# Output projection in three float16 passes for all but four heads, with the weights' high parts made in front of the loop

**Profile.** One profiled execution on the slowest core, in us unless ns is written; L12 is line 12 of the kernel. 1 busy time (PEld: TensorE's weight loads), 2 busy tenths in 40 slices (PEclk: granted clock), 3 DMA queues, 4 the chain that ended last, 5 costly groups with the idle time before them and its releaser, 6 DMA issues.

```text
span 731.8 us, 19410 instructions
## 1 busy us (share of the span) xinstructions
PE 706.4 (97%) x7862; PEld 532.4 (73%) x7862; DVE 599.3 (82%) x1288; ACT 527.1 (72%) x1060; POOL 42.5 (6%) x78
## 2 busy tenths in 40 slices
PE   8889999999999999999999999999999999987897
PEld 5547877787778777777777777777777777555696
DVE  5679989998999899989998999899989885249933
ACT  3547888888888888888888888888788889114321
POOL 1000000000000000000000000000020000113200
PEclk9999999999999999999999999999999999999989
DMA  6200170000000000000000000000000000100001
GB/s 159 86 32 1 37 227 34 2 21 15 33 3 16 18 34 2 13 22 34 2 8 27 34 2 6 29 34 2 2 2 1 2 3 2 32 1 1 1 1 27
DMA packets 9164, 18.40 MB, mean 25 GB/s; under 512 B 1003, under 2 KB 4595, under 8 KB 9076
## 3 DMA queue, kind: packets, MB, share of 16 engines
q1 hardware_dynamic: 8148, 17.00, 7.4%
q10 hardware_dynamic: 928, 0.15, 0.2%
HBM read 16.24 MB, written 0.46 MB: 23 GB/s over the span
## 4 chain that ended last, share of the span: by engine, by line
PE 63%; DVE 28%; ACT 3%; issue 2%; DMA 2%; POOL 0%; SPq 0%; DVEq 0%
DVE mx L1307 13%; DVE plo L1321 8%; PE bank L685 8%; PE bank L686 7%; PE bank L687 7%; PE bank L704 5%; PE bank L706 5%; PE bank L705 5%; PE bank L663 5%; PE bank L882 3%; PE bank L612 2%; PE bank L636 2%; DMA cf<-in_ctx 2%; PE bank L627 2%; PE bank L671 1%
## 5 line engine op out<-in xcount | busy, mean ns | idle before, releaser
L1118 ACT ACTIVATE prob<-bank 125x512 f32<-125x512 f32 (+1 forms) x384 | 209.8, 546 | 77.5 <-PE bank L687 74.6
L1321 DVE TENSOR_TENSOR plo<-prob,phi 125x512 f16<-125x512 f32 (+1 forms) x384 | 236.4, 620 | 32.2 <-ACT phi L1120 28.2
L1307 DVE TENSOR_REDUCE mx<-bank 128x1 f32<-128x500 f32 x336 | 216.8, 669 | 2.4 <-PE bank L663 2.1
L1120 ACT ACTIVATE phi<-bank 125x512 f16<-125x512 f32 (+1 forms) x384 | 209.3, 545 | 0.0
L704 PE MATMUL bank<-cs,phi 125*128 125x97 f16 x1344 | 205.5, 207 | 0.9 <-DVE plo L1321 0.9
L706 PE MATMUL bank<-cs,plo 125*128 125x97 f16 x1344 | 204.6, 206 | 0.0
L705 PE MATMUL bank<-cs,phi 125*128 125x96 f16 x1344 | 204.1, 206 | 0.0
L705 PEld LDWEIGHTS bank<-cs,phi 125*128 125x128 f16 x1344 | 130.7, 97 | 30.6
L704 PEld LDWEIGHTS bank<-cs,phi 125*128 125x128 f16 x1344 | 130.0, 97 | 28.9 <-DVE plo L1321 11.6
L685 PE MATMUL bank<-qhi,cT 97*125 97x512 f16 (+1 forms) x384 | 140.4, 366 | 0.7 <-ACT qhi L1044 0.5
L686 PE MATMUL bank<-qlo,cT 96*125 96x512 f16 (+1 forms) x384 | 135.9, 354 | 0.0
(11 more groups left out here) (234 smaller groups left out, 869.9 us busy)
## 6 DMA issues: line engine op xcount, KB each, us to landing
cf<-in_ctx SPq DMA_DIRECT2D x16, 562.5 KB
fc<-in_L_ffn_fc2s SPq DMA_DIRECT2D x1, 2048.0 KB, 19.6
wkv<-in_L_xattn_Wkv SPq DMA_DIRECT2D x2, 384.0 KB, 11.1
wq<-in_L_xattn_Wq SPq DMA_DIRECT2D x1, 512.0 KB, 4.8
wproj<-in_L_xattn_Wproj SPq DMA_DIRECT2D x1, 512.0 KB, 15.8
x1p<-x SPq DMA_DIRECT2D x2, 224.0 KB
out<-res SPq DMA_DIRECT2D x2, 224.0 KB, 2.7
xin<-in_x SPq DMA_DIRECT2D x1, 224.0 KB
```

The costliest lines, as they stand in the source:

```text
L1118: act.activation(prob[i % 3][:, 0:HW[g]], src, ACT.Exp).then_inc(prob_ready, 1)
L1120: act.activation(phi[i % 3][:, 0:HW[g]], src, ACT.Exp).then_inc(phi_ready, 1)
L1307: dve.tensor_reduce(mx[:, j // GROUPS, j % GROUPS:j % GROUPS + 1], mx_bank(b, j)[:, 0:GW], X, ALU.max).then_inc(mx_done, 1)
L1321: dve.tensor_tensor(plo[i % 3][:, 0:HW[g]], prob[i % 3][:, 0:HW[g]], phi[i % 3][:, 0:HW[g]], ALU.subtract).then_inc(plo_ready, 1)
```

**Old kernel.**

| what | value |
|---|---|
| median of three runs | 731.6 us (731.29 to 731.85) |
| the profiled execution, its own time | 733.55 us |
| its span | 731.8 us |
| busy share: PE, DVE, ACT, POOL | 97%, 82%, 72%, 6% |
| chain that ended last: PE, DVE, ACT | 63%, 28%, 3% |
| ACT copy cT<-bank, 96x1000 (L1044), mean | 1,009 ns |
| ACT split of context 1 in front of the loop | 44.55 to 45.71 us |

**Task.**

```python
q = (x @ Wq).reshape(b, lq, H, DK).transpose(0, 2, 1, 3)
kv = (y @ Wkv).reshape(b, lkv, 2, H, DK).transpose(2, 0, 3, 1, 4)
k, v = (kv[0], kv[1])
atten = jax.nn.softmax(jnp.einsum('bhid,bhjd->bhij', q, k) * SCALE, axis=-1)
res = jnp.einsum('bhij,bhjd->bhid', atten, v)
res = res.transpose(0, 2, 1, 3).reshape(b, lq, H * DK)
out = res @ Wproj + bproj
```

**Change tried.** Of 16 steps (two groups of eight, two heads each), steps 2 to 15 are done in float16: ScalarE writes the high part of oT for a step, VectorE the low part, into four buffers each that lie on tiles of the loop; TensorE adds Uhi x hi, Ulo x hi and Uhi x lo. The first four heads of the first group stay in float32. Uhi is made by four more ScalarE copies in front of the loop, Ulo by two VectorE subtractions in the last batch. The split of the experts' second bias (1 x 1024) moves from GpSimd to ScalarE, behind the high parts, and to VectorE, behind the selection masks.

```diff
...
         Mhi = sb("Mhi", [C, H, E], F16)
         Mlo = sb("Mlo", [C, H, E], F16)
         U = sb("U", [E, H, C])
+        Uhi = sb("Uhi", [E, H, C], F16)
 
 
         first_space = ExitStack()
...
         rden = early("rden", [P, HALF_TILES[0]])
         on = [early(f"on{g}", [P, HALF_TILES[g], E]) for g in range(2)]
 
+        Ulo = cf[0][0:E, :, :].rearrange("k j e -> k (j e)").bitcast(F16)[:, 0:H * C].rearrange("e (h c) -> e h c", c=C)
+
+        def two_parts(t):
+            return [t[:, a * ROWS:(a + 1) * ROWS].rearrange("e (b n) -> e b n", n=2 * N) for a in range(2)]
+
+        OHI = two_parts(cs[2][0:E, :, :, :].rearrange("e a j k -> e (a j k)"))
+        OHI += two_parts(cT[0][0:E, :, :, :].rearrange("e a j k -> e (a j k)"))
+        OLOW = two_parts(aT[0:E, :].bitcast(F16)) + two_parts(cs[1][0:E, :, :, :].rearrange("e a j k -> e (a j k)"))
         early_space.close()
         oT_space.close()
 
...
             "qhi_ready", "qlo_ready", "cshi_ready", "cslo_ready"))
 
         ones_ready = sem("ones_ready")
+        ulo_ready, ohi_ready, olow_ready, part_done, b2h_ready = (sem(n) for n in (
+            "ulo_ready", "ohi_ready", "olow_ready", "part_done", "b2h_ready"))
         bvb_ready = sem("bvb_ready")
         warm_ready = sem("warm_ready")
         mask_ready = sem("mask_ready")
...
         OLO = [YG + 6 + 3 * e for e in range(NE - 1)] + [YG + 5 + 3 * (NE - 1)]
         OUT_READY = [OLO[-1] + 1, OLO[-1] + 2]
 
+        PARTS = 4
+        PART16 = list(range(2, H))
+        Y_AT = [11, 13, 14]
         EARLY_GROUPS = 5
         SEARCH_GROUPS = [2, 2, 2, 2, 1, 1, 1]
         assert EARLY_GROUPS + sum(SEARCH_GROUPS) == 2 * NE
...
                 pool.wait_ge(f_pool, n)
                 pool.tensor_tensor(frs[:, tiles], fve[:, tiles], neghalf[0:CAP, tiles], ALU.pow).then_inc(f_pool, 1)
 
-            pool.wait_ge(ld_late, LD_LATE)
-            pool.tensor_copy(b2h[:, :, :], b2r[:, :, :]).then_inc(b2_ready, 1)
-            pool.wait_ge(b2_ready, 1)
-            pool.tensor_tensor(b2l[:, :, :], b2r[:, :, :], b2h[:, :, :], ALU.subtract).then_inc(b2_ready, 1)
             for g in range(2):
                 f_rstd(1 + 2 * g, AGGR3[g], slice(g * TT // 2, (g + 1) * TT // 2))
             f_rstd(5, AGGR4, slice(0, TT))
...
             pool.wait_ge(f_pool, 9)
             pool.tensor_tensor(ylo[:, :, :], y1[:, :, :], yhi[:, :, :], ALU.subtract).then_inc(f_pool, 1)
 
+
+        def part_of_oT(s):
+
+            g, k = divmod(s, H // 2)
+            return oT[:, g * B // 2:(g + 1) * B // 2, 2 * k * N:2 * (k + 1) * N]
 
         @blk.tensor
         def _(pe):
...
             pe.wait_ge(const_ready, CONSTS)
             pe.wait_ge(phi_ready, CHUNKS * B)
             prep("o0", B - 1)
-            pe.wait_ge(oT_ready, B)
             for g in range(2):
-                if g == 1:
-                    pe.wait_ge(oT_ready, 2 * B)
                 for k in range(H):
                     if g == 0 and k == H // 4:
                         prep("o1", B - 1)
                     if g == 1 and k == 4:
                         turn_y(0)
-                    ins = pe.matmul(bank[g][:, 0:HALF], U[:, k, :],
-                                    oT[:, g * B // 2:(g + 1) * B // 2, k * N:(k + 1) * N],
-                                    start=(k == 0), stop=(k == H - 1))
+                    s = g * H // 2 + k // 2
+                    if s not in PART16:
+                        ins = pe.matmul(bank[g][:, 0:HALF], U[:, k, :],
+                                        oT[:, g * B // 2:(g + 1) * B // 2, k * N:(k + 1) * N],
+                                        start=(k == 0), stop=(k == H - 1))
+                        continue
+                    r = PART16.index(s)
+                    if r == 0:
+                        pe.wait_ge(ulo_ready, 2)
+                    pe.wait_ge(olow_ready, r + 1)
+                    n = slice(k % 2 * N, (k % 2 + 1) * N)
+                    hi, lo = OHI[r % PARTS][:, :, n], OLOW[r % PARTS][:, :, n]
+                    pe.matmul(bank[g][:, 0:HALF], Uhi[:, k, :], hi, start=(k == 0), stop=False)
+                    pe.matmul(bank[g][:, 0:HALF], Ulo[:, k, :], hi, start=False, stop=False)
+                    ins = pe.matmul(bank[g][:, 0:HALF], Uhi[:, k, :], lo, start=False, stop=(k == H - 1))
+                    if k % 2 == 1 and k < H - 1:
+                        ins.then_inc(part_done, 1)
                 done(ins)
             turn_y(1)
 
...
                                         stop=(e == NE - 1 and part == 1), skip_group_check=True)
                 done(ins)
 
-            pe.wait_ge(b2_ready, 2)
+            pe.wait_ge(b2_ready, 1)
             hidden(0)
             for e in range(NE):
                 if e + 1 < NE:
...
 
             def make_u(g):
                 act.wait_ge(mu_full, g + 5)
-                copy(U[:, heads(g), :], bank[U_BANK[g % 2]][0:E, :].rearrange("p (a k) -> p a k", k=P)).then_inc(mu_ready, 1)
+                m = bank[U_BANK[g % 2]][0:E, :].rearrange("p (a k) -> p a k", k=P)
+                copy(U[:, heads(g), :], m)
+                copy(Uhi[:, heads(g), :], m).then_inc(mu_ready, 1)
 
             def split_context(b):
                 act.wait_ge(ld_ctx[b % 2], (b // 2 + 1) * 16)
...
                 copy(qhi[b // 2 % 2][E:E + 1, b % 2, g * HW[0]:g * HW[0] + HW[g]],
                      MX16[g][0:1, 0:HW[g]]).then_inc(mxT_ready, 1)
 
+            def high_part(s):
+
+                r = PART16.index(s)
+                if r >= PARTS:
+                    before = PART16[0:r - PARTS + 1]
+                    if before[-1] == H // 2 - 1:
+                        act.wait_ge(f_pe, 1)
+                    else:
+                        act.wait_ge(part_done, len([t for t in before if t != H // 2 - 1]))
+                copy(OHI[r % PARTS], part_of_oT(s)).then_inc(ohi_ready, 1)
+
             def half(b):
                 last = b == B - 1
                 for i in range(CHUNKS):
...
             prep("c0", 1)
             for b in range(B):
                 half(b)
+            act.wait_ge(oT_ready, B)
             prep("o0", B - 1)
+            for s in PART16[0:2]:
+                high_part(s)
             prep("o1", B - 1)
+            for s in PART16[2:]:
+                if s == H // 2:
+                    act.wait_ge(oT_ready, 2 * B)
+                high_part(s)
+            act.wait_ge(ld_late, LD_LATE)
+            copy(b2h[:, :, :], b2r[:, :, :]).then_inc(b2h_ready, 1)
 
 
             n = [0]
...
                 dve.tensor_tensor(on[g][:, :, :], o[:, 0:n, 0:E], bc(rden[:, 0:n], [P, n, E], 2),
                                   ALU.mult).then_inc(on_ready, 1)
 
+            def split_u(h):
+                dve.wait_ge(mu_ready, 8)
+                n = slice(h * H // 2, (h + 1) * H // 2)
+                dve.tensor_tensor(Ulo[:, n, :], U[:, n, :], Uhi[:, n, :], ALU.subtract).then_inc(ulo_ready, 1)
+
+            def low_part(s):
+
+                r = PART16.index(s)
+                dve.wait_ge(ohi_ready, r + 1)
+                dve.tensor_tensor(OLOW[r % PARTS], part_of_oT(s), OHI[r % PARTS], ALU.subtract).then_inc(olow_ready, 1)
+
             def half(b):
                 last = b == B - 1
                 j = 0
                 for i in range(CHUNKS):
+                    if last and i in (6, 13):
+                        split_u(i // 13)
                     if i + 1 < CHUNKS:
                         low_parts(b, i + 1)
                     elif not last:
...
                                            ALU.subtract, ALU.mult), at if j == tiles[-1] else None)
 
 
-            dve.wait_ge(oT_ready, 2 * B)
             dve.wait_ge(const_ready, CONSTS)
+            for s in range(PART16[0], Y_AT[0]):
+                low_part(s)
             for g in range(2):
                 tiles = range(4 * g, 4 * g + 4)
                 dve.wait_ge(f_pe, 1 + 2 * g)
                 done(dve.tensor_scalar(yT[:, g * HALF:(g + 1) * HALF], bank[g][:, 0:HALF], bpr[:, 0:1], None, ALU.add))
                 if g == 0:
+                    for s in range(Y_AT[0], Y_AT[1]):
+                        low_part(s)
                     dve.wait_ge(ld_late, LD_LATE)
                 dve.wait_ge(f_pe, 2 + 2 * g)
                 done(dve.tensor_tensor(x2[:, 4 * g:4 * g + 4, :],
                                        bank[2 + g][0:CAP, :].rearrange("p (a k) -> p a k", k=P),
                                        x1p[:, 4 * g:4 * g + 4, :], ALU.add))
+                if g == 0:
+                    for s in range(Y_AT[1], Y_AT[2]):
+                        low_part(s)
                 f_stats(x2, tiles, AGGR3[g])
+                if g == 0:
+                    for s in range(Y_AT[2], H):
+                        low_part(s)
                 dve.wait_ge(f_pool, 2 + 2 * g)
                 f_norm(xf, x2, tiles, NORM3[g])
             dve.wait_ge(f_pe, 5)
...
             done(dve.tensor_copy(sel[:, 0, :, :], mask[1]))
             settle()
```

(2 more changed lines are left out.)

**Effect.** New time over old: 0.9968, so close to no change.

| | before | changed |
|---|---|---|
| median of 18 runs each | 731.99 us (731.29 to 734.03) | 730.28 us (727.92 to 731.69) |
| ratio of the two | | 0.9968, 95% interval 0.9958 to 0.9977 |
| span of the profiled execution | 731.8 us | 729.5 us |
| PE, DVE, ACT busy | 97%, 82%, 72% | 96%, 84%, 74% |

A forecast was written before the change was run, and what follows sets the result against it. The prediction took TensorE's queue to set the end where the change acts, in the projection. From 731.6 us it took 5.0 for the passes and added 0.3, 1.0 and 0.1, giving 728.0 us, between 726.9 and 729.4.

The forecast's parts named there:

- TensorE sets the end in the projection, and the passes remove 5.0 us: Projection: TensorE's queue sets the end; 28 head products go from 0.753 to 0.57 us each, removing 5.0 us.
- The parts keep pace but for 0.3 us at the third float16 step: Projection: high and low parts barely keep pace with TensorE's 1.14 us per two heads; third step waits, 0.3 us lost.
- VectorE has little else to do in the projection: Projection: VectorE and ScalarE have little else to do while the chain of waits runs through the matmuls; no size given.
- The weights' low parts cost 1.0 us in the last batch: Last batch: 2 x 1.25 us enter VectorE's queue with 0.71 us free per period; TensorE delayed about 0.5 us each, 1.0 us.
- The bias's low part costs 0.1 us, the copies in front of the loop nothing: Bias's low part, about 1.2 us, goes into a 1.08 us wait: 0.1 us; added front copies fit in ScalarE's slack.
- The sum and the range: Whole kernel: 731.6 - 5.0 + 0.3 + 1.0 + 0.1 = 728.0 us, expected between 726.9 and 729.4 us.

**Why the prediction was right in its direction and its gain too large.**

The forecast was 728.0 us, between 726.9 and 729.4; the measured median is 730.28 us. The main cause of the measured gain is the three float16 passes: 28 head products go from 0.753 to 0.567 us each. With the passes alone and nothing to feed them, the stretch from the last batch's normalised sums to the second group's y fell from 26.19 to 21.03 us, by 5.16 us; with all heads put back to float32 it was 26.19 us again. The change keeps 2.8 us of that, because the making of the parts gives back 1.46 us in the projection and 0.9 us in the last batch.

- **TensorE sets the end in the projection, and the passes remove 5.0 us.** Right in the second half: 5.16 us, a float32 product at 0.753 us being 3.98 times a float16 pass of 0.189 us. The Trainium skill's "FP8 and Floating Point Precision", section "TensorE Precision Notes", has true float32 as four passes through the array; the trace agrees, by this 3.98. The first half failed. TensorE sets the end in the kernel before and with the passes alone, where the second group's y follows 0.39 us behind the start of the last pass. In the changed kernel the chain of waits leaves it at the third float16 step and runs from 633.11 us to that y through VectorE and GpSimd, without a matmul.
- **The parts keep pace but for 0.3 us at the third float16 step.** This is the term that was mis-sized: feeding cost 1.46 us. The rates were right: a low part takes VectorE 1.00 us against 1.13 us of passes. The wait at the third step was there too, 0.43 us. What was not seen is that its cause, ScalarE's copy of the last batch's second half in front of the third high part, leaves VectorE idle for 1.01 us and late from then on: it wins back only 0.13 us a step, and then the first group's y, residual and statistics come in between, so TensorE waits another 0.58 us near the end. Moving one high part ahead of that copy took 0.71 us off the stretch.
- **VectorE has little else to do in the projection.** This failed as well: the sum held no term for the first group's y, residual, statistics and normalisation, which stand among the low parts in VectorE's queue. In the changed kernel the last two low parts run beside GpSimd's reciprocal roots, which then take 0.98 and 1.73 us instead of 0.24 and 1.05; the normalisation is late and, standing in front of the second group's y on VectorE, delays that by 0.43 us. With the low parts moved ahead of the statistics GpSimd took 0.24 and 1.05 us, after 110 us of idleness. The Trainium skill's "SBUF — State Buffer", section "Who interferes with whom", says that a VectorE instruction with two inputs in SBUF contends with a GpSimd instruction that reads SBUF; the trace agrees, with 1.42 us more in the two operations. The two waits and this delay, 0.43 + 0.58 + 0.43 us, are 1.44 of the 1.46 us.
- **The weights' low parts cost 1.0 us in the last batch.** Right: 0.9 us; without them the last batch took 20.48 us again, as before.
- **The bias's low part costs 0.1 us, the copies in front of the loop nothing.** Right within 0.1 us for the bias (2.91 against 2.90 us between its neighbours) and 0.14 us for the 576 us that hold the copies; the subtraction that follows them starts 18.06 us behind ScalarE's first copy of x1T, before 18.04.
- **The sum and the range.** With the measured terms the sum is 5.16 - 1.46 - 0.90 = 2.8 us, or 728.8 us from the 731.6 us that it started from. The feeding alone adds 1.2 us to the forecast, which would still lie in the range; the other terms take 0.4 us off again (0.2 us more won by the passes, 0.1 us less lost at the weights and 0.1 us less at the bias). Of the 1.5 us from there to the median, 0.4 are the start: the forecast stood on three runs of the kernel before, and the median of 18 is 731.99 us. The remaining 1.1 us lie in no stretch that the change touches. They are put down to the scatter of executions, for which the forecast had no term, and this is not shown: the 18 of the changed kernel spanned 3.8 us, and the five with a mean granted clock of 0.997 or more took 727.9 to 729.1 us, the thirteen at 0.995 or less 729.0 to 731.7 us. In profiles the time behind the projection was 78.4 or 80.0 to 80.1 us, with where and how long TensorE's granted clock was at 0.5, and the start in front of the loop varied from 28.4 to 29.5 us; why the clock falls as it does stays open. When it was run again the changed kernel took 729.0 us beside 731.85 us for the kernel before. The 2.8 us of the stretches lie in the interval of both comparisons, 1.7 to 3.1 us and 2.5 to 4.4 us.

**What to carry to other kernels.**

A cheaper TensorE pass must be fed, and the engine that feeds it can become the one that sets the end. Follow the feeding engines in their own order of instructions, with everything that stands among the feeding work, not by their rate alone: a late start that is won back at 0.13 us a step lasts to the end of the stage. When VectorE gets more subtractions of two SBUF tiles, look at what GpSimd does beside them and who waits for that. Where a stage behind the change varies by 1 or 2 us between executions, judge a change of that size by the stretch that it concerns, between events of the trace.

**What the runs showed of the hardware that was not expected.**

TensorE's granted clock fell to 0.5 in the expert stage, for about 7 us in one profile of the changed kernel (TensorE was busy for 4.00 of the 4.00 us from 690 to 694 us ahead of it) and in two shorter stretches in another (1.20 of the 2.00 us ahead of the first, 7.00 of the 7.00 us from 688 to 695 us ahead of the second); the two differ by 1.6 us behind the projection. GpSimd's two small operations on 112 x 4 elements took 2.7 us beside VectorE's subtractions and 1.3 us without; of the 1.80 us in which they ran beside them (645.70 to 646.68 and 646.76 to 647.58 us) 1.42 us were lost.
